# All keys projected in the first phase, the second half split later by GpSimd

### Which function is being tuned?

```python
def _L0_xattn_ref(x, z, Wq, Wkv, Wo):
    ...
    Q = (x @ Wq.T).reshape(B, xN, NUM_HEADS, HEAD_DIM)
    KV = (z @ Wkv.T).reshape(B, zN, 2, NUM_HEADS, HEAD_DIM)
    K = KV[:, :, 0]
    V = KV[:, :, 1]
    attn = jnp.einsum('bqhd,bkhd->bhqk', Q, K) * SCALE
    attn = jax.nn.softmax(attn, axis=-1)
    O = jnp.einsum('bhqk,bkhd->bqhd', attn, V).reshape(B, xN, DIM)
    return O @ Wo.T
```

### What does the change do?

The second half of the keys is projected in the first phase, in 8 pieces of 512 keys (2 ahead of the first unit of maxima, in place of 2 value projections, the others between the units). ScalarE copies it unsplit to `k_raw1`; GpSimd splits it later into `k_hi` and `k_lo`, after their first content was stored. The store of this half moves from pair 1 to pair 0. Pair 1 is stacked from DRAM, in the first phase, and the stores of the first half are issued between the chunks of pair 0. The load of the K and V weights is split in two. GpSimd sets the rows of ones after the first layer norm's factor. The value projections use three banks instead of two.

```diff
-KEY_STEPS = (1, 5, 9, 13)
-EARLY_V, LATE_V = 2, 2
+EARLY_K1, LATE_V = 2, 2
...
-        def values_between(un):
-
-            n = VB - EARLY_V - LATE_V
-            return range(EARLY_V + n * un // UNITS, EARLY_V + n * (un + 1) // UNITS)
+        def projections_between(un):
+
+            n = NPC - EARLY_K1 + VB - LATE_V
+            at = range(EARLY_K1 + n * un // UNITS, EARLY_K1 + n * (un + 1) // UNITS)
+            return [("k", i) if i < NPC else ("v", i - NPC) for i in at]
 
         def value_bank(v):
 
-            return 6 + v % 2
+            return 5 + v % 3
...
             def store_k(m, c):
 
-                sp.wait_ge(s("kl_done"), 2 * c + 2 if m == 0 else NPC + c + 1)
-                rows_of = slice(m * P + (P // 2 if m == 0 else 0), (m + 1) * P)
+                if m == 0:
+                    sp.wait_ge(s("kl_done"), 2 * c + 2)
+                else:
+                    sp.wait_ge(s("k1_split"), 2 * c + 2)
+                first = RP if m == 0 else 0
                 for hl, part in enumerate((k_hi, k_lo)):
-                    sp.dma_start(kd[rows_of, hl, c * CK:(c + 1) * CK], f32(part[P // 2 if m == 0 else 0:, c, :])
+                    sp.dma_start(kd[m * P + first:(m + 1) * P, hl, c * CK:(c + 1) * CK], f32(part[first:, c, :])
                                  ).then_inc(s(f"k_out{c}"), 16)
...
-            sp.dma_start(w_kv, a["wkvT"]).then_inc(s("wkv_in"), 16)
-            for n in range(NPC):
+            sp.dma_start(w_kv[:, 0:P], a["wkvT"][:, 0:P]).then_inc(s("wk0_in"), 16)
+            for n in range(2):
+                load_context(n)
+            sp.dma_start(w_kv[:, P:], a["wkvT"][:, P:]).then_inc(s("wkv_in"), 16)
+            for n in range(2, NPC):
                 load_context(n)
...
+            store_k(0, 0)
             for c in range(1, NC):
                 stack_k(0, c)
-            for row in (0, DH):
-                for j in range(2):
-                    r, dims = HP * j + row, RP + DH * j
-                    sp.dma_start(f32(q_stack[r:r + DH, 1, :]), f32(q_hi[dims:dims + DH, 0, :])).then_inc(s("q_in"), 16)
-            for c in range(NC):
-                stack_k(1, c)
-            for c in range(NC):
                 store_k(0, c)
+                sp.wait_ge(s(f"k_out{c - 1}"), 16 * 2)
+                load_k(1, c - 1)
+            sp.wait_ge(s(f"k_out{NC - 1}"), 16 * 2)
+            load_k(1, NC - 1)
...
-                    if p == 1:
+                    if p == 0:
                         store_k(1, c)
...
+                pool.tensor_tensor(k_hi[:, c, :], k_raw1[:, part], one_col.to_broadcast([P, CK]), ALU.mult
+                                   ).then_inc(s("k1_split"), 1)
+                pool.wait_ge(s("k1_split"), 2 * c + 1)
+                pool.tensor_tensor(k_lo[:, c, :], k_raw1[:, part], f32(k_hi[:, c, :]), ALU.subtract
+                                   ).then_inc(s("k1_split"), 1)
...
-            def k_high_late(c):
-                bank = max_bank(c)
...
+            def k_raw(i):
+                act.wait_ge(s("k_ready"), NPC + i + 1)
+                act.activation(k_raw1[:, i * PK:(i + 1) * PK], ps[:, 4 + i % 4, :], ACT.Copy).then_inc(s("k1_raw"), 1)
...
-            def project_late_k(c):
-                max_free(pe, c)
-                for half in range(2):
-                    ins = mm(ps[:, max_bank(c) + half, :], w_kv[:, P:2 * P],
-                             ct_raw[:, c * CK + half * PK:c * CK + (half + 1) * PK])
-                ins.then_inc(s("k_ready"), 1)
+            def project_late_k(i):
+
+                if i < 4:
+                    pe.wait_ge(s("kl_done"), NPC - 3 + i)
+                else:
+                    pe.wait_ge(s("k1_raw"), i - 3)
+                mm(ps[:, 4 + i % 4, :], w_kv[:, P:2 * P], ct_raw[:, i * PK:(i + 1) * PK]).then_inc(s("k_ready"), 1)
...
-                    for c in keys_at(p, st):
-                        project_late_k(c)
```

More of the change, by code:

```diff
@@ L99, in perceiver @@
         m_dft = place("m_dft", KF, D)
+        weights_at = cursor[0]
+        k_raw1 = place("k_raw1", S)
+        cursor[0] = weights_at
         w_all = place("w_all", KF, sum(n for _, n in PACK))
@@ L264, in all_tiles @@
             return v.unsqueeze(1).to_broadcast([P, QT, D])
-        def values_between(un):
-            n = VB - EARLY_V - LATE_V
-            return range(EARLY_V + n * un // UNITS, EARLY_V + n * (un + 1) // UNITS)
+        def projections_between(un):
+            n = NPC - EARLY_K1 + VB - LATE_V
+            at = range(EARLY_K1 + n * un // UNITS, EARLY_K1 + n * (un + 1) // UNITS)
+            return [("k", i) if i < NPC else ("v", i - NPC) for i in at]
         def value_bank(v):
-            return 6 + v % 2
-        def keys_at(p, st):
-            return [KEY_STEPS.index(st)] if p == 1 and st in KEY_STEPS else []
+            return 5 + v % 3
         def units_at(p, st):
@@ L318, in perceiver @@
             for step_of in range(STEPS):
-                MAX_ORDER += units_at(pair, step_of) + [(c,) for c in keys_at(pair, step_of)]
+                MAX_ORDER += units_at(pair, step_of)
         def max_bank(*entry):
@@ L328, in max_free @@
                 held = MAX_ORDER[at]
[L329 to L332, removed]
+                engine.wait_ge(s("mx_used"), UNITS * held[0] + held[1] + 1)
         def stack_counts(p):
-            return 16 * (6 + 4 * (p // 2))
+            return 16 * ((4 if p % 2 else 6) + 4 * (p // 2))
         def units_of(un):
@@ L410, in _ @@
                 sp.dma_start(f32(q_stack[r:r + DH, 0, :]), f32(q_lo[DH * j:DH * (j + 1), 0, :])).then_inc(s("q0_in"), 16)
+            store_k(0, 0)
             for c in range(1, NC):
                 stack_k(0, c)
-            for row in (0, DH):
-                for j in range(2):
-                    r, dims = HP * j + row, RP + DH * j
-                    sp.dma_start(f32(q_stack[r:r + DH, 1, :]), f32(q_hi[dims:dims + DH, 0, :])).then_inc(s("q_in"), 16)
-            for c in range(NC):
-                stack_k(1, c)
-            for c in range(NC):
                 store_k(0, c)
+                sp.wait_ge(s(f"k_out{c - 1}"), 16 * 2)
+                load_k(1, c - 1)
+            sp.wait_ge(s(f"k_out{NC - 1}"), 16 * 2)
+            load_k(1, NC - 1)
             for p in range(NP - 2):
                 for c in range(NC):
-                    if p == 0:
-                        sp.wait_ge(s(f"k_out{c}"), 16 * 2)
                     if p == 2:
@@ L444, in _ @@
             sp.wait_ge(s("pv_done"), STEPS * NP)
-            sp.dma_start(inverse_dft, a["dft"][3:5].rearrange("m (c p) n -> p m c n", p=P)).then_inc(s("inverse_in"), 16)
+            sp.wait_ge(s("dft_in"), 16 * 2)
+            sp.dma_start(inverse_dft, a["dft"][3:5].rearrange("m (c p) n -> p m c n", p=P)).then_inc(s("dft_in"), 16)
             for pr in range(EP - 2):
@@ L480, in _ @@
             pool.sem_inc(s("ident_ready"), 1)
[L481 to L484, removed]
             rstd_of(0)
-            pool.wait_ge(s("ln_xn"), QT)
+            pool.wait_ge(s("ln_rstd"), 1)
+            for p in range(2):
+                for j in range(2):
+                    r = HP * j + ONE_ROW
+                    pool.memset(f32(k_stack[r:r + 1, p, :]), 1.0).then_inc(s("ones_row"), 1)
+                pool.wait_ge(s("ones_row"), 2 * p + 2)
             step(pool.memset(f32(ident_r), 1.0))
@@ L490, in _ @@
             pool.sem_inc(s("ident_ready"), 1)
[L492 to L495, removed]
+            step(pool.memset(ones, 1.0))
+            step(pool.memset(one_col, 1.0))
             onezero(head_rows.rearrange("p (j d) -> p j d", j=2),
@@ L514, in _ @@
                     [(ALU.is_ge, 0, [[-TOPU, H], [0, DH]], 1), (ALU.is_ge, TOPU - 1, [[TOPU, H], [0, DH]], -1)])
-            step(pool.memset(ones, 1.0))
-            step(pool.memset(one_col, 1.0))
             step(pool.iota(iota.bitcast(mybir.dt.int32), pattern=[[1, L]], base=0, channel_multiplier=0))
@@ L524, in _ @@
             for c in range(NC):
+                part = slice(c * CK, (c + 1) * CK)
+                pool.wait_ge(s("k1_raw"), 2 * c + 2)
+                pool.wait_ge(s(f"k_out{c}"), 16 * 2)
+                pool.wait_ge(s(f"ks_in0{c}"), stack_counts(0))
+                pool.tensor_tensor(k_hi[:, c, :], k_raw1[:, part], one_col.to_broadcast([P, CK]), ALU.mult
[3 more added lines that the diff above has]
+                                   ).then_inc(s("k1_split"), 1)
+            for c in range(NC):
                 pool.wait_ge(s(f"k_out{c}"), 16 * 4)
-                pool.wait_ge(s(f"ks_in0{c}"), stack_counts(0))
             pool.wait_ge(s("v_done"), VB)
@@ L620, in _ @@
                 act.dma_start(rows_of.rearrange("(c g) q -> g c q", c=KF), f32(part)).then_inc(s("q_out"), 16)
-            for v in range(EARLY_V + 4):
-                v_copy(v)
+            for i in range(EARLY_K1 + 2):
+                k_raw(i)
             act.wait_ge(s("q_out"), 16 * 3)
@@ L627, in _ @@
                 r = HP * j
```

(48 more changed lines are left out.)

### What does the profiler show before the change?

The page is one execution under the profiler, slowest core; times in us unless marked ns, Lnnn a source line. Parts: engine busy times, 40 slices in busy tenths (PEclk is TensorE's granted clock), DMA queues, the critical chain, the costliest instruction groups (busy, mean ns, idle before and its releaser), DMA issues.

```text
span 419.4 us, 7544 instructions; the slowest of 8 cores (408.8 to 419.4 us)
## 1 busy us (share of the span) xinstructions
PE 384.1 (92%) x2916; PEld 236.6 (56%) x2916; DVE 289.3 (69%) x403; ACT 211.5 (50%) x410; POOL 74.7 (18%) x97
## 2 busy tenths in 40 slices
PE   1899898888899999999988898998998999999996
PEld 0455544434355555555533475447888997974553
DVE  6369797747579999999922168996597765923231
ACT  1433676646479899899898733210304315322200
POOL 8850000000097000000000005772000004300000
PEclk9989998969779999999999999999999889999999
DMA  7477696336512398983000099400910000091000
GB/s 197 125 162 133 104 201 126 90 123 205 172 46 86 91 273 226 244 223 101 2 2 0 13 320 326 197 2 6 349 47 2 0 2 0 7 345 52 0 2 6
DMA packets 16420, 48.28 MB, mean 115 GB/s; under 512 B 3568, under 2 KB 8192, under 8 KB 15232
## 3 DMA queue, kind: packets, MB, share of 16 engines
q1 hardware_dynamic: 14224, 45.80, 38.7%
q10 hardware_dynamic: 2160, 2.00, 1.9%
HBM read 37.33 MB, written 7.14 MB: 106 GB/s over the span
## 4 chain that ended last, share of the span: by engine, by line
PE 64%; issue 10%; SPq 10%; DVE 7%; ACT 4%; DMA 3%; POOL 1%; ACTq 1%; POOLq 0%; DVEq 0%
PE ps L758 62%; SPq L361 6%; ACT probs L647 3%; DVE h_st L1401 3%; DVE ps L1395 2%; SPq L352 2%; DMA ct_raw<-in_ctxT 2%; PE ps L1234 1%; DMA k_stack<-k_parts 1%; ACTq L614 1%; SPq L416 1%; POOL rstd L469 1%; PE ps L774 0%; DVE stats L1288 0%; SPq L369 0%
## 5 line engine op out<-in xcount | busy, mean ns | idle before, releaser
L1319 DVE TENSOR_REDUCE mxp<-ps 128x2 f32<-128x1024 f32 x128 | 153.6, 1223 | 16.4 <-PE ps L758 15.5
L647 ACT ACTIVATE probs<-ps 128x512 f32<-128x512 f32 x256 | 137.6, 599 | 23.5 <-PE ps L758 14.2
L758 PE MATMUL ps<-q_stack,k_stack 49*128 49x256 f32 x512 | 96.3, 318 | 10.4 <-ACT probs L647 7.5
L758 PEld LDWEIGHTS ps<-q_stack,k_stack 49*128 49x128 f32 x512 | 63.6, 193 | 67.7 <-ACT probs L647 56.2
L758 PE MATMUL ps<-k_stack,q_stack 49*128 49x512 f32 x256 | 93.5, 471 | 2.1 <-DMA k_stack<-k_parts 1.5
L758 PE MATMUL ps<-probs,v_all 128*17 128x256 f32 x1024 | 84.0, 402 | 0.2 <-ACT probs L647 0.2
L758 PEld LDWEIGHTS ps<-k_stack,q_stack 49*128 49x128 f32 x256 | 45.1, 191 | 8.8 <-issue 3.6
L469 POOL TENSOR_TENSOR rstd<-mv,minus_half 128x2 f32<-128x2 f32 x6 | 4.4, 726 | 171.6 <-DVE mv L1291 171.6
L758 PE MATMUL ps<-ct_raw,w_kv 128*128 128x512 f32 x32 | 18.3, 701 | 10.5 <-DMA ct_raw<-in_ctxT 8.5
L758 PEld LDWEIGHTS ps<-probs,v_all 128*17 128x17 f32 x1024 | 17.2, 96 | 18.7 <-issue 1.7
L544 POOL TENSOR_TENSOR hc<-h_st,c_bc 128x256 f32<-128x256 f32 x31 | 21.8, 722 | 17.2 <-DVE h_st L1401 10.4
(11 more groups left out here) (265 smaller groups left out, 545.8 us busy)
## 6 DMA issues: line engine op xcount, KB each, us to landing
w<-in_w SPq DMA_DIRECT2D x8, 2048.0 KB, 15.6
k_stack<-k_parts SPq DMA_DIRECT2D x48, 128.0 KB, 3.1
k_stack<-k_parts SPq DMA_DIRECT2D x48, 64.0 KB, 3.4
ct_raw<-in_ctxT SPq DMA_DIRECT2D x8, 256.0 KB, 8.2
k_stack<-k_hi SPq DMA_DIRECT2D x32, 64.0 KB, 2.3
k_parts<-k_hi SPq DMA_DIRECT2D x4, 512.0 KB, 2.7
k_parts<-k_lo SPq DMA_DIRECT2D x4, 512.0 KB, 3.6
w_all<-in_packed SPq DMA_DIRECT2D x2, 1006.0 KB, 7.8
```

Of the source, the lines that this page charges most:

```text
L647: act.activation(probs[:, g % PRING, :], ps[:, score_bank(p, st, j), :], ACT.Exp, scale=SCALE).then_inc(s("p_ready"), 1)
L758: return pe.matmul(out, lhsT, rhs, start=start, stop=stop, skip_group_check=True)
L1319: dve.tensor_reduce(mxp[:, p % 2, :, qt, c:c + 1], ps[:, bank:bank + 2, :], AX.X, ALU.max).then_inc(s("mx_used"), 1)
```

### How long did it take before?

| | before |
| --- | --- |
| median of 3 runs (lowest) | 415.75 us (415.34) |
| span of the profiled execution, slowest core (its own time is not recorded apart) | 419.4 us |
| spans of the 8 cores | 408.8 to 419.4 us |
| mean granted TensorE clock of the cores | 0.955 to 0.983 |
| TensorE / VectorE / ScalarE / GpSimd busy | 92% / 69% / 50% / 18% |
| 20 to 35 us: granted clock, DMA share | 0.86, 0.69 |
| 35 to 50 us | 1.00, 0.70 |
| 48 to 74 us | 0.93, 0.80 |
| 74 to 100 us | 0.87, 0.42 |
| 100 to 122 us | 0.77, 0.40 |
| 122 to 143 us | 1.00, 0.29 |

### Did it help?

New time over old: 1.0262, so slower.

The kernel after took 434.55 us (median of 6 runs, 426.85 to 439.47) against 417.78 us for the kernel before. The ratio is 1.0262 with a 95% interval of 1.0143 to 1.0382: slower, though not clearly by more than 2%. Medians take in every execution, while the ratios and their intervals leave out those in which one die ran over 1% longer at a lower clock or which took over 1.5% more than the fastest, so that the ratio here goes by three of the six runs after (426.85, 426.93 and 431.96 us). The profiled execution took 431.96 us, its slowest core spans 430.0 us.

What follows compares the result with a forecast made beforehand. The first phase was taken as bound by TensorE's order of projections and maxima, pair 1 as stretched by late key projections. 415.75 - 21.3 + 7.8 - 1.0 + 3.0 + 1.0 = 405.3, less about 1.3: 404 us (397 to 411).

Steps and rivals of the forecast that it cites:

- Pair 1 loses its late keys, 39.26 to about 20.5 us, and pair 2 goes from 22.56 to about 20.0 us: Pairs 1 and 2: without the four late key chunks and their stalls, 18.8 + 2.5 = 21.3 us come off the path.
- Eight projections cost 7.8 us in the first phase: First phase, where TensorE has no slack: eight 512-column key projections at 0.98 us each add 7.8 us.
- Two late keys ahead of the first unit and the split weight load give 1 us: Before the first unit: two late keys replacing two values, with free banks, and the split weight load return about 1 us.
- Chunks come 3 us late behind stores and loads: SyncE's queue in pair 0: stores and pair 1's loads between chunks make chunks 2 and 3 about 3 us late.
- The stores in pair 0 cost 1 us there: Pair 0: the 4 MB of stores now placed there cost 1 us.
- The slowest cores lose most clock and so gain most, 1.3 us more: Pairs 0 to 2: the slowest cores lose most clock there, so gain most, taking about 1.3 us more off.
- The way to slower: Chunks of pair 0, then loads of pairs 2 and 3, some 12 us late; clock falls, another 10 us: about 422 us.

### Why was the prediction wrong?

The prediction was 404 us (397 to 411), faster by 11.7 us. Measured were 434.55 against 417.78 us, slower by 2.6% (1.4 to 3.8%).

**The main cause** of the measured outcome is clock that TensorE lost where the prediction had it recover, and the profiled execution of 431.96 us shows how much. Core 4 had neither of the two long stretches that follow and spans 408.8 us, 2.4 us less than before. Six cores ran at a granted clock of 0.81 from 21 to 179 us; core 0, one of them, spans 420.7 us, 12 us more than core 4. The slowest, core 6, stood at 0.50 from 66 to 103 us as well, in pair 0, and spans 430.0 us, another 9 us.

**What in the change brings it** is shown in part. One line that the prediction did not price moves GpSimd's memsets of the rows of ones behind the first layer norm's factor. They hold VectorE's two normalisations for 7.28 instead of 0.74 us, to the same 15.64 us on every core. Moved alone in the kernel before, on one chip, they took its median from 419.74 to 430.2 us, and two neighbouring cores had a mean clock of 0.93 or less in 7 of 13 runs against 0 of 22 (on another chip in 0 of 4 against 0 of 7). Put back alone in the kernel after, they took it from 424.49 to 417.48 us on one chip and from 420.24 to 415.47 us on another, with such cores in 3 of 12 runs instead of 4 of 6 and in 0 of 4 instead of 1 of 4; the times fell both times, but these counts are too few to show the cause in this kernel. With the memsets still late and only the transfers back in the order of before, the kernel took 412.33 us beside 419.87 us and had such cores in 1 of 4 runs, so that the memsets alone do not decide the time. Why a core stays at 0.50 through most of pair 0 stays open.

How far the kernel came out slower was in part a matter of the measurement. The kernel after, unchanged, took 420.24 us beside 421.51 us for the kernel before on a second chip, and 424.49 beside 419.74 us on a third. The span of its median core (over all cores of all runs) was 419.05 us in the first measurement and 410.4 and 410.2 us in these two.

Point by point, on the median core. On the chip with most runs it went from 413.3 to 410.2 us, 3.1 us less; 11.7 were forecast, for the slowest core.

- *Pair 1 loses its late keys, 39.26 to about 20.5 us, and pair 2 goes from 22.56 to about 20.0 us*: right for the core that was read. Pair 1 takes 20.05 us and pair 2 20.1 us where the clock is full. But on the median core pair 2 took only 20.8 us before, so 0.7 us and not 2.5 was to be had there. On core 4 pair 1 gave 17.5 us back (37.50 to 20.04), and everything ahead of it took 17.3 us more (73.07 to 90.37).
- *Eight projections cost 7.8 us in the first phase*: right. With no wait for chunks the phase takes 30.6 instead of 22.9 us, 7.7 us more.
- *Two late keys ahead of the first unit and the split weight load give 1 us*: failed in sign, since the held normalisation was put at nothing. The first unit starts 2.4 us later (28.5 against 26.1 us); with the memsets early it starts at 24.9 us, 1.2 us earlier, as forecast.
- *Chunks come 3 us late behind stores and loads*: mis-sized. The waits are 1.7 to 2.9 us on each core in one profiled execution, 0 to 3.4 and 0 to 4.0 us in two others, but the clock then stands at 0.50 for 5 to 10 us. The first phase takes 36.3 us, 5.7 more than the 30.6 it takes with pair 1 stacked from on-chip memory and the stores last. With that order the median core was 10.2 us under before (402.85 against 413.05) and not 3.1, so the order of transfers is the largest miss on the median core; its price is rough, since that kernel's output was not the reference's and it ran on another chip.
- *The stores in pair 0 cost 1 us there*: as forecast, 25.8 against 24.8 us for pair 0, though what the 1 us consists of was not separated.
- *The slowest cores lose most clock and so gain most, 1.3 us more*: the step that failed for the measured outcome. The clock was read as a loss that ends with the stalls of pair 1. It fell to 0.81 also on cores that waited for no chunk, and to 0.50 for 23 to 38 us in pair 0 on the slowest core. On the third chip the slowest core's median lay 6.4 us above the median core before (419.74 against 413.3) and 14.3 us above it after (424.49 against 410.2).
- *The way to slower*, late chunks for 12 us and 10 us of low clock: not what happened. The waits were a quarter to a third of that, and the 0.81 held through pairs that waited for nothing.

The stages add up to what the median core shows: 2.4 us for the start, 13.4 for the first phase and 1.0 for pair 0, less 19.1 for pair 1 and 0.7 for pair 2, is 3.0 us less.

Putting the memsets early gains less than its start promises: the first unit starts 3.6 us sooner, yet the median core gains only 2.6 us, since chunks 2 and 3 come no earlier (first phase 38.1 instead of 36.3 us).

### What carries over to other kernels?

A memset on one partition can look free: price an instruction of GpSimd by what VectorE does meanwhile, above all when both sides of VectorE's instruction are in SBUF. In a program on all cores read the granted clock of every core, and compare the median core beside the slowest: here the median core gained 3.1 us and the slowest lost, because single cores ran long at a lower clock. Loads that move ahead of others in one queue are priced by the first consumer behind them, with the time at half clock that follows its wait.

### What did the runs show of the hardware?

- A third level of the granted clock, 0.81, held by cores 0 to 3, 6 and 7 but not 4 and 5, up to about 157 us long, begun within 2 us and ended within 2 us on all cores that had it (in other runs of the kernel after cores 0 and 1 alone, or 2 and 3, had a mean clock of 0.89 to 0.92). In the kernel before it came too, on cores 2 and 3 between 20 and 34 us and on cores 4 to 7 for 2 to 4 us around 20 us, and went by itself. What ends it stays open.
- At a clock of 0.50 the loop of a pair, with TensorE busy throughout, does not always win the clock back soon: core 6 after stood at 0.50 from 66 to 103 us (242 matmuls in 37 us; at 0.81 later 233 in 23 us), core 7 from 70 to 76 us, in the same loop.
- Two 128 by 256 normalisations took 7.28 us beside memsets of 1 by 4096 elements (3.5 us each): a memset that writes a single partition holds VectorE all the same.
